# A third low tile for a single buffer of x1's second half, low matmul steps last, ScalarE's high halves ahead of relu

**Trace summary.** How to read it: one execution, slowest core, us unless ns; L and a number is a source line. 1 busy time by engine, 2 the same in 40 slices (tenths; PEclk the granted TensorE clock), 3 DMA queues, 4 the chain that set the end, 5 groups by cost and what they waited for, 6 DMA issues and landing times.

```text
span 2120.9 us, 27203 instructions
## 1 busy us (share of the span) xinstructions
PE 2052.1 (97%) x6876; PEld 1292.6 (61%) x6876; DVE 1984.4 (94%) x915; ACT 1685.1 (79%) x4942; POOL 1517.5 (72%) x832
## 2 busy tenths in 40 slices
PE   4999999999999999999999999999999999999998
PEld 2566666666666666666666666666666666666654
DVE  3999999999999999999999999999999999999991
ACT  2788888878878878878878878878888888888873
POOL 5678778778777778777778778778777777776430
PEclk9999999999999999999999999999999999999999
DMA  7778878778877777877877877877877877877840
GB/s 215 217 190 219 220 190 216 219 190 215 224 193 211 218 191 212 228 192 207 223 193 206 231 193 204 226 193 202 232 194 201 232 191 199 238 196 194 227 106 0
DMA packets 124049, 426.66 MB, mean 201 GB/s; under 512 B 25554, under 2 KB 25938, under 8 KB 115715
## 3 DMA queue, kind: packets, MB, share of 16 engines
q1 hardware_dynamic: 92562, 322.24, 48.3%
q0 software_dynamic: 31472, 104.25, 26.6%
HBM read 195.97 MB, written 12.60 MB: 98 GB/s over the span
## 4 chain that ended last, share of the span: by engine, by line
PE 63%; POOL 16%; issue 15%; ACT 2%; DVE 2%; DMA 2%; SPq 0%; POOLq 0%; DVEq 0%; ACTq 0%
PE ps L688 51%; POOL z_low L338 13%; PE ps L666 10%; POOL zs L330 1%; POOL gates L318 1%; DVE z L496 1%; ACT ps L560 1%; ACT z_high L592 1%; DMA rot<-field_rows 1%; PE ps L777 1%; DVE z L448 0%; DMA x_arr<-x 0%; POOL gathered L303 0%; DVE z_low L457 0%; SPq L225 0%
## 5 line engine op out<-in xcount | busy, mean ns | idle before, releaser
L338 POOL TENSOR_TENSOR z_low<-z,z_high 128x2048 fp32r<-128x2048 f32 x128 | 589.7, 4607 | 264.3 <-ACT z_high L592 241.0
L303 POOL DMA_INDIRECT gathered<-in_table,row_no x256 | 595.9, 2328 | 60.3 <-issue 53.9
L592 ACT ACTIVATE z_high<-z 128x2048 fp32r<-128x2048 f32 x320 | 606.8, 1912 | 38.2 <-DVE z L496 38.1
L560 ACT ACTIVATE ps<-ps,b_sb 128x64 f32<-128x64 f32 x2048 | 598.6, 321 | 10.0 <-PE ps L688 9.9
L496 DVE TENSOR_TENSOR z<-x_arr,rot_ps 128x2048 f32<-128x2048 f32 x256 | 573.6, 2282 | 23.1 <-ACT rot_ps L606 23.1
L496 DVE TENSOR_TENSOR z<-x_arr,rot 128x2048 f32<-128x2048 f32 x256 | 574.3, 2284 | 7.7 <-DMA x_arr<-x 7.7
L688 PE MATMUL ps<-z_high,w_high 128*128 128x512 f32 x1280 | 487.1, 461 | 31.5 <-POOL z_low L338 30.7
L560 ACT ACTIVATION_READ_ACCUMULATOR ps<-ps,b_sb 128x1 f32 x2048 | 496.1, 242 | 0.0
L457 DVE TENSOR_TENSOR z_low<-z,z_high 128x2048 fp32r<-128x2048 f32 x192 | 443.7, 2311 | 32.8 <-ACT z_high L592 30.9
L666 PE MATMUL ps<-z,w_sb 128*128 128x512 f32 x1024 | 461.9, 594 | 6.3 <-ACT ps L560 4.4
L688 PE MATMUL ps<-z,w_sb 128*128 128x512 f32 x1024 | 461.4, 593 | 0.7 <-DVE z L496 0.7
(11 more groups left out here) (53 smaller groups left out, 1182.6 us busy)
## 6 DMA issues: line engine op xcount, KB each, us to landing
rot<-field_rows SPq DMA_DIRECT2D x256, 512.0 KB, 6.2
x_arr<-x SPq DMA_DIRECT2D x128, 512.0 KB, 6.1
x_arr<-x SPq DMA_DIRECT2D x256, 256.0 KB, 7.0
zs<-z POOLq DMA_DIRECT2D x64, 1024.0 KB, 11.6
fields<-field_rows SPq DMA_DIRECT2D x63, 512.0 KB, 10.3
leftover<-field_rows SPq DMA_DIRECT2D x64, 256.0 KB, 3.9
z_parts<-leftover POOLq DMA_DIRECT2D x63, 256.0 KB, 3.8
field_rows<-gathered POOLq DMA_DIRECT2D x62, 128.0 KB, 2.5
```

Source lines behind the costliest of these rows:

```text
L303: pool.indirect_dma_start(gathered[:, j * D:(j + 1) * D], None, table, bass.IndirectOffsetOnAxis(ap=row_no[:, part, n:n + 1], axis=0)).the ...
L338: pool.tensor_tensor(z2_low[:, LOW_SLOT[p], :, :], z[:, SLOT2[p], :, :], z2_high[:, HIGH_SLOT[p], :, :].bitcast(F32), op=ALU.subtract).the ...
L560: last = act.activation(ps[rows, half, at:at + D], ps[rows, half, at:at + D], ACT.Relu, bias=bias[rows, :], accum_out=sums[rows, e:e + 1])
L592: act.activation(z2_high[:, HIGH_SLOT[p], :, :], z[:, SLOT2[p], :, :], ACT.Copy).then_inc(high_ready, 1)
```

**Starting point.**

| what | before |
|---|---|
| device time, median of 3 runs (lowest to highest) | 2119.91 us (2119.4 to 2119.92) |
| profiled execution: own time, span | 2122.57 us, 2120.9 us |
| TensorE busy | 2052.1 us (97%) |
| VectorE busy | 1984.4 us (94%) |
| ScalarE busy | 1685.1 us (79%) |
| GpSimd busy | 1517.5 us (72%) |
| one phase of the steady state, 1000.60 to 1032.30 us: TensorE, VectorE, ScalarE, GpSimd busy | 31.20, 30.83, 26.12, 25.11 us |
| DMA engines' busy share in that phase | 0.76 |

**Reference program.**

```python
def _cin_layer(h, h0, W, b):
    Hn = h.shape[1]
    Mn = h0.shape[1]
    Wr = W.reshape(W.shape[0], Hn, Mn)
    x = jnp.einsum('bhd,bmd,ohm->bod', h, h0, Wr) + b[None, :, None]
    return jax.nn.relu(x)
...
x1 = _cin_layer(h0, h0, W1, b1)
next_hidden = x1[:, :64]
direct1 = x1[:, 64:]
direct2 = _cin_layer(next_hidden, h0, W2, b2)
result = jnp.concatenate([direct1, direct2], axis=1)
return jnp.sum(result, axis=-1)
...
h = jnp.maximum(h @ W_top1 + b_top1, 0.0)
h = jnp.maximum(h @ W_top2 + b_top2, 0.0)
y = h @ W_top3
```

**Patch.** There are four edits. The second half of `x1_arr` (the two slots that pairs 2, 3, 5 and 7 read) is kept in one tile for all phases in place of one for each parity, and the spread into it waits until the eight products of the phase before are done. The space goes to a third slot of `z2_low`. TensorE's split pairs take the two steps with the high half first, on the high half's semaphore alone, and the step with the low half last, after its own wait. ScalarE does the high halves of pairs 4 and 5 and the second rot copy before relu of the next chunk, not after it. GpSimd issues one gather ahead of `low` of pair 3 that stood behind it, and two rot loads of SyncE move against their waits.

```diff
--- before.py
+++ after.py
@@ -58,8 +58,8 @@
 
 HIGH_SLOT = {1: 0, 3: 1, 4: 2, 5: 0, 7: 1}
 HIGH_LAST = {1: (5, 1), 3: (7, 1), 4: (4, 1), 5: (1, 0), 7: (3, 0)}
-LOW_SLOT = {1: 0, 3: 1, 4: 0, 5: 1, 7: 0}
-LOW_LAST = {1: (7, 1), 3: (5, 1), 4: (1, 0), 5: (3, 0), 7: (4, 0)}
+LOW_SLOT = {1: 0, 3: 1, 4: 2, 5: 0, 7: 1}
+LOW_LAST = {1: (5, 1), 3: (7, 1), 4: (4, 1), 5: (1, 0), 7: (3, 0)}
 
 PE_DONE = [PE_ORDER.index(p) + 1 for p in range(PAIRS2)]
 
@@ -93,14 +93,15 @@
         fields = sb("fields", [P, N])
         rot = sb("rot", [P, 2, 4, N])
         x1 = sb("x1", [P, N])
-        x1_arr = sb("x1_arr", [P, 2, 4, N])
+        x1_arr = [[sb(f"x1_arr{s}", [P, 2, N]) for s in range(2)], [sb("x1_turned", [P, 2, N])] * 2]
         z = sb("z", [P, 6, 2, N])
 
         leftover = sb("leftover", [P, N])
         z5, apart = leftover[0:64, :], leftover[64:128, :]
         z5_parts = sb("z5_parts", [P, N], F32R)
         z2_high = sb("z2_high", [P, 3, 2, N], F32R)
-        z2_low = sb("z2_low", [P, 2, 2, N], F32R)
+        z2_low = sb("z2_low", [P, 3, 2, N], F32R)
         zs = sb("zs", [P, 2, N], F32R)
         sums1 = sb("sums1", [P, EX])
         sums2 = sb("sums2", [P, EX])
@@ -218,11 +219,14 @@
                         sp.wait_ge(z2_ready, PAIRS2 * (2 * i + k - 1))
                     sp.wait_ge(x1_ready, 2 * i + k + 1)
                     for u in range(2):
-                        sp.dma_start(x1_arr[:, s, u, :], repeated(u, 0, 32)).then_inc(x1_arr_here[s][0], 16)
+                        sp.dma_start(x1_arr[0][s][:, u, :], repeated(u, 0, 32)).then_inc(x1_arr_here[s][0], 16)
                 else:
+                    if exists(i, k, 1):
+                        sp.wait_ge(z2_ready, PAIRS2 * (2 * i + k))
                     for r in range(2):
                         for u in range(2):
-                            sp.dma_start(x1_arr[64 * r:64 * r + 64, s, 2 + u, :],
+                            sp.dma_start(x1_arr[1][s][64 * r:64 * r + 64, u, :],
                                          repeated(u, 16 * (1 - r), 16)).then_inc(x1_arr_here[s][1], 16)
 
 
@@ -238,7 +242,7 @@
                 load_rot(0, 0, t)
 
             sp.wait_ge(fields_here, 16)
-            load_fields(0, 1, dst=x1_arr[:, 1, 0, :])
+            load_fields(0, 1, dst=x1_arr[0][1][:, 0, :])
             for t in range(4):
                 load_rot(0, 1, t)
             sp.wait_ge(z5_ready, 1)
@@ -252,8 +256,8 @@
                 sp.wait_ge(z5_ready, 2 * i + k + 2)
                 load_apart(i, k + 2)
                 sp.wait_ge(copy_ready, 2 * (2 * i + k) + 1)
+                load_rot(i, k + 2, 2)
                 sp.wait_ge(z2_ready, done + 3)
-                load_rot(i, k + 2, 2)
                 load_rot(i, k + 2, 0)
                 sp.wait_ge(z1_ready, PAIRS1 * (2 * i + k + 2))
                 load_fields(i, k + 2)
@@ -261,7 +265,7 @@
                 load_rot(i, k + 2, 1)
                 for order in range(2):
                     spread_x1(i, k + 1, order)
-                sp.wait_ge(copy_ready, 2 * (2 * i + k) + 2)
                 load_rot(i, k + 2, 3)
 
             for order in range(2):
@@ -361,8 +365,8 @@
                 row_numbers(i + 2, 1)
                 gathers(0, 0, 2)
                 add_products(i, 0)
+                gathers(0, 2, 3)
                 low(i, 0, 3)
-                gathers(0, 2, 3)
                 pool.wait_ge(row_ready, 2 * i + 6)
                 low(i, 0, 5)
                 gathers(0, 3, 4)
@@ -372,8 +376,8 @@
                 row_numbers(i + 3, 0)
                 gathers(1, 1, 3)
                 add_products(i, 1)
+                gathers(1, 3, 4)
                 low(i, 1, 3)
-                gathers(1, 3, 4)
                 low(i, 1, 5)
                 store_group(i + 2)
 
@@ -417,7 +421,7 @@
 
             def source(i, k):
 
-                return x1_arr[:, 1, 0, :] if isinstance(i, int) and 2 * i + k == 1 else fields[:]
+                return x1_arr[0][1][:, 0, :] if isinstance(i, int) and 2 * i + k == 1 else fields[:]
 
             def products16(i, k):
 
@@ -493,7 +497,7 @@
                 if TILE[p] >= 2:
                     dve.wait_ge(copy_ready, 2 * (2 * i + k) + TILE[p] - 1)
                     factor = rot_ps[:].rearrange("p a n -> p (a n)")
-                dve.tensor_tensor(z[:, SLOT2[p], :, :], x1_arr[:, k, 2 * ARR[p]:2 * ARR[p] + 2, :],
+                dve.tensor_tensor(z[:, SLOT2[p], :, :], x1_arr[ARR[p]][k][:],
                                   factor.unsqueeze(1).to_broadcast([P, 2, N]), op=ALU.mult).then_inc(z2_ready, 1)
 
             def phase(i, k, last=False):
@@ -614,12 +618,11 @@
                 if exists(i, k, 1):
                     sum2(i, k - 1)
                 high(i, k, 3)
+                high(i, k, 4)
+                copy_rot(i, k, 3)
+                high(i, k, 5)
                 if not last:
                     relu1(i, k + 1)
-                high(i, k, 4)
-                high(i, k, 5)
-                copy_rot(i, k, 3)
-                if not last:
                     sum1_begin(i, k + 1)
                     sum1_end(i, k + 1)
                 high(i, k, 7)
@@ -682,8 +685,8 @@
 
             def parts(i, k, products, begin=False, end=False):
 
-                for a in range(2):
-                    for m, (w, tile) in enumerate(products):
+                for m, (w, tile) in enumerate(products):
+                    for a in range(2):
                         for half in range(2):
                             last = pe.matmul(ps2[k % 2][:, half, :], w[:, a, :], tile[:, a, half * HALF:(half + 1) * HALF],
                                              start=(begin and a == 0 and m == 0),
@@ -707,12 +710,14 @@
                     n = PARTED.index(p)
                     w = slice(2 * n, 2 * n + 2)
                     z_high, z_low = z2_high[:, HIGH_SLOT[p], :, :], z2_low[:, LOW_SLOT[p], :, :]
+                    pe.wait_ge(high_ready, NH * (2 * i + k) + HALVED.index(p) + 1)
+                    parts(i, k, [(w2_high[:, w, :], z_high), (w2_low[:, w, :], z_high)])
                     if p in POOLED:
                         pe.wait_ge(pool_low_ready, NP * (2 * i + k) + POOLED.index(p) + 1)
                     else:
                         pe.wait_ge(low_ready, NS * (2 * i + k) + SPLIT.index(p) + 1)
-                    last = parts(i, k, [(w2_high[:, w, :], z_high), (w2_low[:, w, :], z_high), (w2_high[:, w, :], z_low)],
-                                 end=end)
+                    last = parts(i, k, [(w2_high[:, w, :], z_low)], end=end)
                 else:
                     pe.wait_ge(z2_ready, PAIRS2 * (2 * i + k) + p + 1)
                     n = FULL.index(p)
```

**Predicted.** TensorE was taken to bound each 31.7 us phase, with about 31.2 us its own work. Removing its 0.44 us wait over 62 phases saves 27 us: 2119.9 - 27 gives 2093 us, 8 times in 10 between 2086 and 2117 us.

**Outcome.** The edit saved 1.8% of the run time.

| what | before | after |
|---|---|---|
| device time, median (lowest to highest) | 2119.65 us (2116.86 to 2119.92) | 2081.63 us (2079.01 to 2082.94) |
| span of the profiled execution | 2120.9 us | 2081.2 us |
| mean distance of two phases | 31.72 us | 31.09 us |
| VectorE, GpSimd busy | 1984.4, 1517.5 us | 1985.7, 1417.0 us |

The ratio of after to before is 0.9821, with a 95% interval from 0.9805 to 0.9836: 38.0 us less. The mean distance is worked out from TensorE's timeline, from one start of pair 0's first step to the next, over 54 phases in the middle; the 0.63 us between the two, times 62, is 39 us, so the gain lies in the phases and not at the ends. In most phases of after the distance is 31.01 or 31.02 us.

The account below looks back on a forecast made before the run.

Parts of the forecast that it names:

- TensorE sets the pace, and eight matmuls ahead of the low tile win its wait: Pair 3 on TensorE: eight of twelve matmuls, about 1.9 us, go before GpSimd's low tile and cover the 0.44 us wait.
- What is left is TensorE's own work: Once its wait is gone, each phase is bounded by TensorE's own work, about 31.2 us of 31.7 us.
- 0.44 us by 62 phases, 27 us: TensorE's wait per phase for pair 3's low tile, times 62 full phases, as the whole saving: 27 us.
- Both of VectorE's waits go: ScalarE's high halves 4 and 5 and rot copy before relu should remove VectorE's waits of 0.47 and 0.34 us.
- The price of the single tile: Spread of x1's second half after product 7: an estimated 11.2 us against 11.0 us until product 2 needs it.

**Why the prediction was right in direction and wrong in size.**

**The main cause.** The kernel before was paced by a loop that goes round once per phase, through GpSimd, VectorE and ScalarE. GpSimd subtracts twice in a phase, for the low halves of pairs 3 and 5, and two things stood between the two: a gather of 3 us on GpSimd, and beside it pair 3's twelve matmuls on TensorE, whose low tile the second subtraction reuses. So the second subtraction started 3.28 us after the first had ended and was still running, by 0.94 us, when VectorE started a product of two SBUF tiles; VectorE's product stood still until GpSimd was through (3.09 us, 2.28 alone), and its delay came back through ScalarE's relu sums and the high half of pair 3 to GpSimd's next subtraction, one phase of 31.65 us later. The third low tile takes away the wait for the matmuls, the gather's new place the wait for the gather, and the second subtraction starts 2.41 us after the first (1002.17 and 1004.58 us), as soon as ScalarE's high half for it is there. The kernel before with the edits to the tiles, SyncE and GpSimd, but without the new orders on TensorE and ScalarE, took 2103.5 us, 15.3 us less; with the gather alone put back, the changed kernel went from 2081.6 to 2107.4 us, 25.8 of its 38.0 us; and the kernel before with half of the subtraction for pair 5 left out took 2097.8 us, 21.5 us less.

**"TensorE sets the pace, and eight matmuls ahead of the low tile win its wait": the step that failed.** The forecast took TensorE's one wait in each phase, that for the low tile of pair 3, as what the phase was too long by, and let eight of twelve matmuls fill it. TensorE's new order alone did remove that wait, and gave 11.8 us (2107.1 us), not 27. TensorE then waited 0.29 us per phase for ScalarE's negated product instead. Of the loop this order takes off the branch of the matmuls alone, and the gather beside them keeps the second subtraction nearly as late: 3.09 us after the first, where it was 3.28. That fits the 0.14 us per phase that the order did bring. So it was in part luck that the direction came out right: most of the gain hangs on edits to which the forecast gave nothing.

**"What is left is TensorE's own work": right.** With the loop cut, TensorE does set the pace: in a phase of 31.02 us after, it is busy for 31.02 us, and from 200 to 1900 us its waits come to 0.5 us. TensorE's own work is the floor, as forecast; lifting its wait by its own order alone does not reach it.

**0.44 us by 62 phases, 27 us: under-sized.** This is the term that puts the forecast's 2093 us some 11 us too high. It took the idle time shown before TensorE's matmuls for what the wait cost. The profile's idle time counts from the modelled end of the last matmul, and successive groups of two overlap. By starts, a group of two low matmuls at 1018.79 us was followed at 1019.92, 1.13 us later, where 0.47 is the step elsewhere; the next step took 0.57. So the stall cost 0.66 + 0.10 = 0.76 us in that phase, with 0.50 shown as idle. Over 54 phases the mean was 31.72 us against 31.01 in after's undisturbed phases, 0.71 us; after's mean of 31.09 leaves 0.63, and that by 62 is 39 us, with 38.0 measured. The range ended at 2086 us, 4 us too high.

**Both of VectorE's waits go: right, but worth nothing by themselves.** From 200 to 1900 us the wait for high halves fell from 22.6 to 5.0 us and the one for the rot copy from 19.5 us to none. Yet ScalarE's new order alone took 2121.1 us, ratio 1.0010 (1.0000 to 1.0020): VectorE arrived earlier at the product that stands still beside GpSimd, and that grew from 3.09 to 3.58 us. Once the tiles and the gather had been changed, the same order was worth 12.1 us (2103.5 to 2091.4 us), and TensorE's order then 9.8 us (2091.4 to 2081.6 us).

**The price of the single tile: no price.** The forecast had 11.2 us from product 7 to the last landing, at the edge of what there was. Of the four transfers the last began 1.9 us after the first, not 4.2, and the median landing was 4.4 us, not 7.0, so some 6.3 us were used of 10.7 by the median, 8.8 by the longest landing (6.9 us). The first half is now issued 3.2 us ahead of the second (1005.58 and 1008.74 us), where it was 1.3 us before (1017.92 and 1019.25 us), so the old figures may have been those of transfers that queued behind it; this was not tested by itself.

**What was left out.** The forecast gave no term to the third low tile, nor to the gather's place, on an engine that was idle for 28% of the span. Without the gather's place alone 25.8 of the 38.0 us are gone. How the 38 us divide between the edits depends on the order in which they are added: ScalarE's order gives nothing first and 12.1 us after the tiles and the gather.

**What to carry to other kernels.**

The engine that is busiest, and that waits, need not be the one that sets the pace: follow a wait back for a whole period, through engines with slack, and see whether the path closes on itself. Where an instruction on that path waits for two things that end within some tenths of a microsecond of each other, both have to go before it pays; here taking one away brought 0.14 of 0.71 us. Compare the durations of one operation at one shape along the timeline; where the same shape takes 2.28 us at one place and 3.09 at another, there is a wait inside the instruction that no idle time shows. Size a stall on TensorE by the distance of starts, not by the idle time beside it.

**What the runs showed of the hardware.**

A VectorE operation on two SBUF tiles, 2.28 us long alone, made almost no headway while GpSimd's subtraction ran. Wherever it began 0.3 us or more before GpSimd's end, it ended 2.14 to 2.16 us after that end: in the kernel before GpSimd ended at 1027.75 and VectorE at 1029.90 us; in the changed kernel 1002.17 and 1004.32, 1009.20 and 1011.36; with ScalarE's order alone 1024.58 and 1026.73; with the gather put back 1019.60 and 1021.76. Where VectorE began first, GpSimd was the one to wait: with the tiles and GpSimd's edits alone its subtraction began 0.53 us before VectorE's ended and took 5.02 us, not 4.6. Products whose second factor lay in PSUM took 2.28 us beside GpSimd's subtraction as elsewhere. The Trainium skill has this rule under "SBUF — State Buffer", section "Who interferes with whom": a VectorE instruction with two SBUF inputs contends with a GpSimd instruction that reads SBUF, and the second to issue is blocked until the first is through. This case's traces agree, with the numbers above.

The profile counts this blocked time as busy: VectorE's busy time was 2023.8 us in the run with ScalarE's order alone and 1938.2 us in the run with half of pair 5's subtraction, for the same VectorE program.
